# Token sums on one engine, a weight block loaded ahead of the tables, and the down stage's first tiles split inside the last quad

**Trace summary.** One profiled execution on the slowest core, in us unless ns is written; L12 is line 12 of the kernel. 1 busy time (PEld: TensorE's weight loads), 2 busy tenths in 40 slices (PEclk: granted clock), 3 DMA queues, 4 the chain that ended last, 5 costly groups with the idle time before them and its releaser, 6 DMA issues.

```text
span 494.0 us, 6071 instructions
## 1 busy us (share of the span) xinstructions
PE 473.8 (96%) x2169; PEld 382.3 (77%) x2169; DVE 269.1 (54%) x413; ACT 173.0 (35%) x275; POOL 249.4 (50%) x233
## 2 busy tenths in 40 slices
PE   7999999999899999999999897999999999999995
PEld 7878767676578788888888786887888888888884
DVE  3788997689876633535535551424875312213453
ACT  6569655233322343343352412224023333231000
POOL 4435799679655878788878221113123333333010
PEclk9999999999999999999999999999999999999999
DMA  8310243001100202111211126664111110000111
GB/s 289 142 61 26 82 155 110 0 1 43 44 0 1 86 1 85 42 44 54 74 42 43 42 72 168 171 174 138 43 34 33 40 43 6 2 0 0 65 42 64
DMA packets 32473, 31.66 MB, mean 64 GB/s; under 512 B 15552, under 2 KB 25792, under 8 KB 32448
## 3 DMA queue, kind: packets, MB, share of 16 engines
q1 hardware_dynamic: 32448, 31.34, 20.8%
HBM read 27.06 MB, written 4.26 MB: 63 GB/s over the span
## 4 chain that ended last, share of the span: by engine, by line
PE 67%; SPq 9%; DVE 9%; issue 6%; POOL 5%; DMA 2%; ACT 2%; POOLq 0%; DVEq 0%; ACTq 0%
PE ps L1252 8%; PE ps L1251 8%; SPq L398 8%; PE ps L922 7%; PE ps L924 7%; PE ps L923 7%; PE ps L1142 6%; PE ps L1141 6%; PE ps L1143 6%; PE ps L1283 4%; PE ps L1281 4%; DVE xn L1297 2%; POOL RH L470 1%; DVE yg L1451 1%; PE ps L930 1%
## 5 line engine op out<-in xcount | busy, mean ns | idle before, releaser
L1251 PE MATMUL ps<-AH,GU 128*128 128x512 f32 (+1 forms) x184 | 69.7, 382 | 0.0
L1252 PE MATMUL ps<-AL,GU 128*128 128x512 f32 (+1 forms) x184 | 69.3, 380 | 0.0
L922 PE MATMUL ps<-AH,WH 128*128 128x512 f32 (+1 forms) x160 | 60.5, 378 | 1.0 <-POOL WL L442 0.6
L924 PE MATMUL ps<-AH,WL 128*128 128x512 f32 (+1 forms) x160 | 58.9, 368 | 0.0
L923 PE MATMUL ps<-AL,WH 128*128 128x512 f32 (+1 forms) x160 | 58.9, 368 | 0.0
L620 POOL TENSOR_TENSOR FL<-gbuf,FH 128x512 fp32r<-128x512 f32 x22 | 28.5, 1294 | 50.2 <-ACT FH L903 50.2
L922 PE MATMUL ps<-WH,AH 128*128 128x512 f32 x112 | 44.1, 393 | 5.1 <-DVE AL L1591 3.7
L1646 DVE SCALAR_TENSOR_TENSOR gbuf<-ps,oscale,gbuf 128x512 f32<-128x512 f32 x22 | 16.5, 751 | 55.9 <-PE ps L1252 55.9
L924 PE MATMUL ps<-WH,AL 128*128 128x512 f32 x112 | 43.6, 389 | 0.0
L923 PE MATMUL ps<-WL,AH 128*128 128x512 f32 x112 | 43.6, 389 | 0.0
L611 POOL TENSOR_TENSOR WL<-wraw,WH 128x1024 fp32r<-128x1024 f32 x6 | 14.9, 2484 | 54.3 <-ACT WH L887 44.0
(11 more groups left out here) (203 smaller groups left out, 1086.8 us busy)
## 6 DMA issues: line engine op xcount, KB each, us to landing
wraw<-w_stream SPq DMA_DIRECT2D x25, 512.0 KB, 3.3
GU<-gu_table SPq DMA_DIRECT2D x64, 88.0 KB, 2.5
out<-xr SPq DMA_DIRECT2D x8, 256.0 KB, 2.0
xr<-x_rows SPq DMA_DIRECT2D x3, 512.0 KB, 6.8
oraw<-oct_raw SPq DMA_DIRECT2D x1, 1056.0 KB, 9.6
wraw<-w_out SPq DMA_DIRECT2D x2, 512.0 KB, 3.4
DN<-dn_table SPq DMA_DIRECT2D x32, 32.0 KB, 1.9
gu_table<-tpos SPq DMA_DIRECT2D x2, 352.0 KB, 3.2
```

The source lines that it names most:

```text
L922: pe.matmul(out_ap, sH, mH, start=start, stop=False)
L924: return pe.matmul(out_ap, sL, mH, start=False, stop=stop)
L1251: pe.matmul(bank, w, AH[:, t, tokens], start=t == 0, stop=False)
L1252: mm = pe.matmul(bank, w, AL[:, t, tokens], start=False, stop=t == KT - 1)
```

**Starting point.**

| | before |
|---|---|
| median of three runs | 496.81 us |
| profiled execution, its own time | 495.75 us |
| its span in the trace | 494.0 us |
| PE busy | 473.8 us (96%) |
| DVE busy | 269.1 us (54%) |
| POOL busy | 249.4 us (50%) |
| ACT busy | 173.0 us (35%) |
| DMA, mean over the span | 64 GB/s |
| granted PE clock | 0.998 |

**Task.**

```python
# 1024 tokens (2 x 512) of width 512; everything is float32
h   = rmsnorm(x, ln1_w)
h   = x + mamba2(h, ...)                                  # stage 1: mixer
h2  = rmsnorm(h, ln2_w)
mlp = (silu(h2 @ gate_w.T) * (h2 @ up_w.T)) @ down_w.T    # stage 2: INTER = 1792
x   = layernorm(x + h + mlp)
x   = layernorm(x + oct_ffn(x, w_gate, w_up, w_down))     # stage 3: ternary octonion FFN
```

**Change tried.** The two token sums, the difference t_sum(2) and the two low parts that were on POOL go to DVE. The load of down block 2 is issued ahead of the waits and of the tables; blocks 3 to 6 then follow 8, 24, 40 and 56 of the 64 table loads instead of 32, 48, 64 and 64 (block 2 followed 16). ACT splits the second halves of hidden tiles 0 and 1 during the last gate pair and the first halves in the last up pair, ahead of down block 0; DVE makes their low parts between u2 and u3 of the same pair.

```diff
-            for n in range(IN_BLOCKS + 2, FIRST_DOWN + 2):
+            for n in range(IN_BLOCKS + 2, FIRST_DOWN + 3):
                 load_w(n)
...
-            for g in range(OCT // 2):
-                for i in (2 * g, 2 * g + 1):
-                    for k in range(OCT):
-                        load_gu(i, k)
-                load_w(FIRST_DOWN + 2 + g)
-            load_w(STREAM - 1)
+            for i in range(OCT):
+                for k in range(OCT):
+                    load_gu(i, k)
+                if i % 2 == 0:
+                    load_w(FIRST_DOWN + 3 + i // 2)
...
@@ gpsimd
-            pool.wait_ge(lo2, TILES)
-            for kt in range(2, KT):
-                pool.tensor_tensor(hraw[:, 6 + kt, :], f(AH[:, kt, :]), f(AL[:, kt, :]), ALU.add
-                                   ).then_inc(x_high, 1)
-            pool.wait_ge(x_low, 2)
-            pool.wait_ge(x_high, 2)
-            pool.tensor_tensor(t_sum(2), x_sum(B22), x_sum(B12), ALU.subtract).then_inc(t3_made, 1)
             split_w(IN_BLOCKS + 2)
             split_w(IN_BLOCKS + 3)
...
-            t_lo_of(0, 1)
-            t_lo_of(2, 2)
...
@@ scalar
             pair_w_hi(t, 1, c12_ps, pair_of(t, 0))
+            act.wait_ge(x_made, KT)
+            first_h_hi(1)
             pair_gates(t, False)
             copy_p1(t, 1)
+            first_h_hi(0)
             first_down_hi(0)
-            act.wait_ge(x_low, 2)
-            first_h_hi(0)
-            first_h_hi(1)
             first_down_hi(1)
...
@@ tensor
-                pe.wait_ge(h_lo, 2 * (hf + 1))
+                pe.wait_ge(h_lo, 4)
...
@@ vector
-            for kt in range(2):
-                dve.tensor_tensor(hraw[:, 6 + kt, :], f(AH[:, kt, :]), f(AL[:, kt, :]), ALU.add).then_inc(x_low, 1)
+            for kt in range(KT):
+                dve.tensor_tensor(hraw[:, 6 + kt, :], f(AH[:, kt, :]), f(AL[:, kt, :]), ALU.add).then_inc(x_made, 1)
             make_unit(0, 2)
...
+            dve.tensor_tensor(t_sum(2), x_sum(B22), x_sum(B12), ALU.subtract).then_inc(t_made, 1)
             make_unit(0, 3)
...
+            t_lo_of(0, 1)
             make_unit(1, 1)
+            t_lo_of(2, 2)
             t_lo_of(1, 3)
...
-            def shared_sums(t, s):
+            def shared_sums(t, s, between=None):
...
                 dve.tensor_tensor(u2[:, :], p1[:, s, :], ps[4 * s + 1][:, :], ALU.add).then_inc(u2_made, 1)
+                if between is not None:
+                    between()
                 dve.wait_ge(p7_ps, p + 1)
                 dve.tensor_tensor(u3[:, :], p1[:, s, :], ps[4 * s + 1][:, :], ALU.add).then_inc(u3_made, 1)
...
-            gate_pair(NJ // 2 - 1)
-            up_pair(NJ // 2 - 1, first_h)
+            gate_pair(NJ // 2 - 1, lambda: first_h_lo(1))
+            up_pair(NJ // 2 - 1, lambda: first_h_lo(0))
```

More of the change, by code:

```diff
@@ L215, in build @@
         h_hi, h_lo, down_used = sem("h_hi"), sem("h_lo"), sem("down_used")
-        x_low, x_high, t_dve, t3_made, t_hi = (sem(n) for n in ("x_low", "x_high", "t_dve", "t3_made", "t_hi"))
-        t_lo_pool, t_lo_dve = sem("t_lo_pool"), sem("t_lo_dve")
+        x_made, t_made, t_hi, t_lo = sem("x_made"), sem("t_made"), sem("t_hi"), sem("t_lo")
         q_step, q_made, q_hi, q_lo = sem("q_step"), sem("q_made"), sem("q_hi"), sem("q_lo")
@@ L556, in _ @@
             residual(pool, TILES - 1)
-            pool.wait_ge(lo2, TILES)
-            for kt in range(2, KT):
-                pool.tensor_tensor(hraw[:, 6 + kt, :], f(AH[:, kt, :]), f(AL[:, kt, :]), ALU.add
-                                   ).then_inc(x_high, 1)
-            pool.wait_ge(x_low, 2)
-            pool.wait_ge(x_high, 2)
-            pool.tensor_tensor(t_sum(2), x_sum(B22), x_sum(B12), ALU.subtract).then_inc(t3_made, 1)
             split_w(IN_BLOCKS + 2)
             split_w(IN_BLOCKS + 3)
-            def t_lo_of(i, hi):
-                pool.wait_ge(t_hi, hi)
-                pool.tensor_tensor(TL[:, i], t_sum(i), f(TH[:, i]), ALU.subtract).then_inc(t_lo_pool, 1)
-            t_lo_of(0, 1)
-            t_lo_of(2, 2)
             def weight_sums(t, s):
@@ L794, in _, with t_hi_of @@
             next_w_hi(0, 1)
-            def t_hi_of(i, ready, count):
-                act.wait_ge(ready, count)
+            def t_hi_of(i, made):
+                act.wait_ge(t_made, made)
                 act.activation(TH[:, i], t_sum(i), ACT.Copy).then_inc(t_hi, 1)
@@ L826, in _ @@
             gate(1, 0)
-            t_hi_of(0, t_dve, 1)
-            t_hi_of(2, t3_made, 1)
+            t_hi_of(0, 1)
+            t_hi_of(2, 2)
             gate(1, 1)
-            t_hi_of(1, t_dve, 2)
-            t_hi_of(3, t_dve, 3)
+            t_hi_of(1, 3)
+            t_hi_of(3, 4)
             q_hi_of(QUAD0, 0, None)
@@ L1166, in pair_products @@
                     pe.wait_ge(unit, 4 * t - 2 + 2 * s)
-                    pe.wait_ge(t_lo_pool, 2)
-                    pe.wait_ge(t_lo_dve, 2)
+                    pe.wait_ge(t_lo, 4)
                 else:
@@ L1506, in _ @@
             dve.wait_ge(lo2, TILES)
-            for kt in range(2):
-                dve.tensor_tensor(hraw[:, 6 + kt, :], f(AH[:, kt, :]), f(AL[:, kt, :]), ALU.add).then_inc(x_low, 1)
+            for kt in range(KT):
+                dve.tensor_tensor(hraw[:, 6 + kt, :], f(AH[:, kt, :]), f(AL[:, kt, :]), ALU.add).then_inc(x_made, 1)
             make_unit(0, 2)
-            dve.wait_ge(x_low, 2)
-            dve.tensor_tensor(t_sum(0), x_sum(B12), x_sum(B11), ALU.subtract).then_inc(t_dve, 1)
+            dve.wait_ge(x_made, KT)
+            dve.tensor_tensor(t_sum(0), x_sum(B12), x_sum(B11), ALU.subtract).then_inc(t_made, 1)
+            dve.tensor_tensor(t_sum(2), x_sum(B22), x_sum(B12), ALU.subtract).then_inc(t_made, 1)
             make_unit(0, 3)
[L1513 to L1517, removed]
+            dve.wait_ge(t_made, 1)
+            dve.tensor_tensor(t_sum(1), x_sum(B22), t_sum(0), ALU.subtract).then_inc(t_made, 1)
+            dve.wait_ge(t_made, 3)
+            dve.tensor_tensor(t_sum(3), x_sum(B21), t_sum(1), ALU.subtract).then_inc(t_made, 1)
             make_unit(1, 0)
@@ L1521, in t_lo_of @@
                 dve.wait_ge(t_hi, hi)
-                dve.tensor_tensor(TL[:, i], t_sum(i), f(TH[:, i]), ALU.subtract).then_inc(t_lo_dve, 1)
+                dve.tensor_tensor(TL[:, i], t_sum(i), f(TH[:, i]), ALU.subtract).then_inc(t_lo, 1)
+            t_lo_of(0, 1)
             make_unit(1, 1)
+            t_lo_of(2, 2)
             t_lo_of(1, 3)
@@ L1538, in shared_sums, with gate_pair @@
                 dve.wait_ge(u3_made, p + 1)
-            def gate_pair(t):
+            def gate_pair(t, between=None):
                 p = pair_of(t, 0)
-                shared_sums(t, 0)
+                shared_sums(t, 0, between)
                 dve.wait_ge(p5_ps, p + 1)
@@ L1558, in up_pair @@
                 p = pair_of(t, 1)
-                shared_sums(t, 1)
+                shared_sums(t, 1, between)
                 dve.wait_ge(p5_ps, p + 1)
@@ L1568, in up_pair @@
                 times_gate(t, 1, 0, c21_made, g21_act)
-                if between is not None:
-                    between()
                 dve.wait_ge(c12_ps, p + 1)
@@ L1573, in up_pair @@
                 times_gate(t, 0, 1, c12_made, g12_act)
-            dve.wait_ge(t_lo_pool, 2)
             gate_pair(QUAD0)
@@ L1584, in first_h_lo @@
                 for j in range(2):
-                    dve.wait_ge(h_hi, 2 * hf + j + 1)
+                    dve.wait_ge(h_hi, 2 * (1 - hf) + j + 1)
                     dve.tensor_tensor(AL[:, j, half(hf)], hraw[:, j, half(hf)], f(AH[:, j, half(hf)]),
@@ L1592, in h_lo_of @@
                                   f(AH[:, 2 * parity + e, :]), ALU.subtract).then_inc(h_lo, 1)
-            def first_h():
-                for hf in range(2):
-                    first_h_lo(hf)
-            gate_pair(NJ // 2 - 1)
-            up_pair(NJ // 2 - 1, first_h)
+            gate_pair(NJ // 2 - 1, lambda: first_h_lo(1))
+            up_pair(NJ // 2 - 1, lambda: first_h_lo(0))
             for e in range(2):
```

**Predicted.** TensorE was taken to bound the kernel nearly everywhere, so only its idle time could be won: 3.7 + 1.4 + 0.6 - 0.3 = 5.4 us, kept at 5.1 us for small gaps, giving 491.7 us, range 490.6 to 493.8 us.

**After the run.** The edit saved 1.0% of the run time.

The changed kernel takes 492.96 us (median of seven runs), the kernel before, run beside it, 497.16 us. The ratio is 0.9898, with a 95% interval of 0.9876 to 0.992. One run of the changed kernel, of 965.85 us, is left out of the ratio. The others lie between 491.75 and 493.45 us.

What follows compares the result with a forecast made beforehand.

Steps and rivals of the forecast that it cites:

- 0.3 us for small gaps: Whole kernel: allowance for small new gaps, lowering the summed gain from 5.4 us to the 5.1 us kept.
- Late weights, 3.7 us: Down stage: TensorE's stops for hidden low parts are really weights queued behind table loads; loading earlier removes 3.7 us.
- The charge for the last block, 0.3 us: Last down block: TensorE covers only about 5.5 us of the 5.8 us slot chain, so 0.3 us is charged back.
- The first low parts, 1.4 us: First down block: 1.4 us wait goes; two low parts delay the gate pair's u3 about 0.9 us, without stopping TensorE.
- GpSimd's sums to DVE, 0.6 us: TensorE's 0.6 us wait for GpSimd's weight split goes; DVE takes about 8 us more while waiting for TensorE anyway.
- The way to slower: Before the first quad and in the last, DVE holds TensorE, costing over 5.7 us: near 498.5 us; slower had chance 0.02.

**Why the prediction was right, but 1.3 us too low.**

The forecast was 491.7 us, within 490.6 to 493.8 us, and faster; measured were 492.96 us. Of the 1.3 us, 0.9 are gain that did not come (5.1 us forecast, 497.16 - 492.96 = 4.20 measured); the rest is that the kernel before, run again, took 497.16 and not 496.81 us. In what follows "the unit stage" is the stretch with the plain products, in which the sums of tokens are made, "the last quad" the last gate pair and up pair, and "the down stage" what follows up to stage 3; all are cut at the same marks in every trace.

The main cause of the gain is that TensorE (PE) hardly stands still in the down stage any more: its idle time there fell from 5.04 to 0.51 us and the stage from 77.07 to 71.86 us. Of the 5.1 us of stops before, 1.4 us were for the first low parts of the hidden state and 3.7 us for weights that came late. In the traces the whole change is worth 4.02 us: 0.86 from the unit stage and 5.21 from the down stage, less 2.05 us that the last quad became longer. That the number fell within its range was in part luck: the 2.05 us were not in the forecast beyond 0.3 us for small gaps, and about 0.7 us more than it counted came back with the stops (6.07 us in place of 5.4).

**Late weights, 3.7 us: right.** The forecast said that the stops for hidden low parts in the down stage were weights queued behind the loads of the stage 3 table, since ScalarE makes the high part of a block's weights (WH) before that of its hidden state, and that afterwards TensorE's freeing of the slot would set the pace. With the new order of the loads alone, 3.7 us of stops became 0.5 us, the down stage took 73.58 us, and the kernel 493.29 us beside 497.41. In the changed kernel ScalarE's WH waits for TensorE in each of the last five blocks, where in the kernel before it waited for the DMA in four of them. What the forecast did not see is that two parts of the change each remove most of it. Splitting the first tiles inside the last quad ends the hidden state earlier, so the table loads start 1.4 us after the quads and not 6.0 us, and the weights among them move with them. With the old order put back and all else as changed, TensorE waited 0.9 us and the down stage took 72.89 us. So the order of the loads is worth 3.49 us alone and 1.03 us beside the split. The sum was not harmed, as it counted the 3.7 us once.

**The charge for the last block, 0.3 us: right in kind, 0.5 us measured.** The chain from WH to the last low part of the hidden state (AL) takes 341.63 + 3.73 - 339.59 = 5.8 us there in the changed kernel, and TensorE has some 5.5 us of matmuls to cover it.

```profile
339.59 1.06 ACT L871 ACTIVATE WH<-wraw 128x1024 fp32r<-128x1024 f32 x1 [7.85 <-PE ps L908]
...
341.63 3.73 DVE L1575 TENSOR_TENSOR AL<-hraw,AH 128x1024 fp32r<-128x1024 f32 x2 [7.08 <-ACT AH L861]
```

**The first low parts, 1.4 us: the step that failed.** The forecast took 4.69 us for four such operations as a rate, 2.3 us for the two that moved into the gate pair, had them delay the next sum there (u3) by 0.9 us, and found the sum for the last product still in time. The 1.4 us did go, but the two operations took 4.00 us, u3 came 2.98 us later than before (counted from the start of the last quad), TensorE stood for 1.8 us, and the last quad grew from 17.74 to 19.79 us. With the split put back to where it was, the last quad took 17.74 us again and the 1.4 us stop was back: 492.53 us.

The 4.69 us was no rate. In the kernel before, three of the four took 0.68 us and the fourth 2.89 us (shortest, median and longest, in ns):

```profile
L1586 DVE TENSOR_TENSOR AL<-hraw,AH x4: 684/685/2885, 282.7 to 284.5; 128x512 fp32r<-128x512 f32 x4
```

The fourth, from 284.5 us, stood beside a pass of POOL (GpSimd) that ran from 283.88 to 286.80, and ended at 287.35. In the gate pair both of the moved operations stand beside passes of POOL, which there splits weights. The changed kernel first, then the one in which only ScalarE's high parts were made earlier, so that DVE started at once:

```profile
268.61 1.75 DVE L1570 TENSOR_TENSOR AL<-hraw,AH 128x512 fp32r<-128x512 f32 x1 [1.03 <-ACT AH L839]
270.27 2.33 DVE L1570 TENSOR_TENSOR AL<-hraw,AH 128x512 fp32r<-128x512 f32 x1
```

```profile
266.52 2.85 DVE L1570 TENSOR_TENSOR AL<-hraw,AH 128x512 fp32r<-128x512 f32 x1
269.29 2.33 DVE L1570 TENSOR_TENSOR AL<-hraw,AH 128x512 fp32r<-128x512 f32 x1
```

Each ends 0.54 to 0.56 us after a pass of POOL: at 270.36 and 272.60 after 269.80 and 272.06 in the changed kernel, at 269.37 and 271.62 after 268.82 and 271.08 in the other. So the earlier start only made the first one longer: the two took 5.11 us and the stop stayed at 1.8 us. Moved ahead of POOL's two passes they took 1.83 us, the last quad 17.92 us and the kernel 491.02 us beside 497.41. It is POOL's instructions that hold DVE's, and the 2.05 us of the last quad are the miss.

The Trainium skill has this as a rule: the page "SBUF — State Buffer", section "SBUF: two separate sides", says that DVE and GpSimd share a pair of ports as an exclusive lock held for a whole instruction, and counts a DVE operation with two SBUF inputs against a GpSimd operation that reads SBUF. With that rule the traces agree: each of DVE's two operations ends half a us after one of POOL's passes, whenever it began, and POOL's 768-element pass, which starts while the first of them runs, takes 2.30 us there and 1.86 us without them. The same page of the Trainium skill, section "Who interferes with whom", says that a DVE operation with at most one SBUF input, outside the 2-port modes, does not contend. The trace agrees: the sum u3, which has one operand in PSUM, took 0.69 us beside that pass (268.41 against 268.45 to 270.31, in the run with the early split).

**GpSimd's sums to DVE, 0.6 us: right, a little under.** The forecast had the wait of 0.6 us for a weight split go, and DVE take some 8 us more in time it had. The unit stage is 0.86 us shorter, 34.76 in place of 35.62 us, in all runs that have the sums on DVE and in none of the others, and DVE has 7.4 us more in the whole. The way to slower that the forecast named, DVE holding TensorE before the first quad and in the last one, came true in the last quad alone.

**What a stop costs, a size that the sum had too small.** The stops were counted at the idle time of the waits, but a stop costs some 0.25 us more. These are matmuls of the kernel before around the stop at 309.15 us:

```profile
305.71 0.39 PE L924 MATMUL ps<-WH,AL 128*128 128x512 f32 x1
...
309.49 0.40 PE L923 MATMUL ps<-WL,AH 128*128 128x512 f32 x1
```

Matmuls start 0.23 us after one another here. The last one before the stop is counted busy for its full 0.39 us, and the first one after it is followed only 0.34 us later. From 305.71 to 309.49 are 3.78 us for two steps of 0.23 us, so 3.32 us are lost where the wait says 3.05. The same sum gives 2.03 us for the new stop of 1.76 us in the last quad (2.05 measured), 0.80 us for the 0.6 us in the unit stage (0.86), and in the down stage 5.9 us before and 0.75 us after (5.21 less, measured).

**What to carry to other kernels.**

Before work is moved into another engine's idle gap, look at which of the two that share a path is busy there: the same two subtractions cost 1.3 us where DVE came before GpSimd's pass and 4.0 to 5.1 us behind two of its passes, and a start one us earlier bought nothing. A mean over several operations, one of which stood in a hold, is no rate to plan with (4.69 us for four were three of 0.68 and one of 2.89 us); take the shortest of them and the time of the hold apart.
When one queue serves both urgent and patient loads, the urgent ones are late by all that stands before them. They come in time either by going ahead or by starting the whole queue earlier, and the two gains do not add (3.49 us alone, 1.03 us beside the other).

**What the hardware showed that was not expected.**

Two DVE subtractions with both inputs in SBUF (128x512 each) took turns with two GpSimd passes: the first ended half a us after the end of GpSimd's first pass and the second half a us after the end of its second, whether they began 1.15 us before that second pass or, with the high parts made earlier, 2.26 us before it. That made 4.00 and 5.11 us for the same work. GpSimd paid as well, 0.45 us on its second pass. Where DVE came first the price was GpSimd's alone: in the up pair of the changed kernel the two took 1.29 us, and GpSimd's pass, which starts at 279.69 while the second runs, 2.92 us where the same pass usually takes 2.41. Four token sums of 128x1024 took 4.62 us in the changed kernel with GpSimd idle; two of them took 4.78 us beside GpSimd's two in the kernel before. So moving GpSimd's half over to DVE cost DVE no time at all in that place:

```profile
154.69 4.78 DVE L1508 TENSOR_TENSOR hraw<-AH,AL 128x1024 f32<-128x1024 f32 x2
```

```profile
155.97 4.62 DVE L1491 TENSOR_TENSOR hraw<-AH,AL 128x1024 f32<-128x1024 f32 x4
```

These are rows of DVE's timeline, the first of the kernel before, the second of the changed one.
